# A mixer kernel in which ScalarE, rather than SyncE, issues the restacking transfers of the first two bfloat16 parts of delta*u

## The edit

In the mixer's main loop SyncE no longer issues the transfers of parts 1 and 2, and so no longer waits there for ScalarE's casts; ScalarE waits for its own cast and issues the four transfers behind it, on its own queue. The third part stays with SyncE. The very first chunk, which is made inside the first feed-forward block, is restacked by SyncE as before. In all, 31 chunks times 2 parts times 4 transfers change their issuer.

```diff
@@ SyncE's program
                         if s - LATER[c] == CAST1:
                             keep_du(sy, b, rb % 2, cc)
-                        for part, when in enumerate((CAST1, CAST2, CAST3)):
-                            if s - LATER[c] == when:
-                                restack(sy, b, cc, part)
+
+                        if s - LATER[c] == CAST3:
+                            restack(sy, b, cc, 2)
@@ ScalarE's program
                         if s - LATER[c] == CAST1:
                             part1(act, n, (stacked[(cc + 1) % 2], 16 * 12 * chunk_turn(b, cc)))
+                            restack(act, b, cc, 0)
                         if s - LATER[c] == CAST2:
                             part2(act, n)
+                            restack(act, b, cc, 1)
```

## The program it belongs to

```python
xp = x @ x_proj_w
dt_r = xp[..., :DT_RANK]
Bm = xp[..., DT_RANK:DT_RANK + D_STATE]
Cm = xp[..., DT_RANK + D_STATE:]
delta = jax.nn.softplus(dt_r @ dt_proj_w + dt_proj_b)      # [8, 1024, 512]
...
dA = jnp.exp(delta[..., None] * A[None, None])             # 16 states per channel
dBu = delta[..., None] * Bm[:, :, None, :] * u[..., None]
def step(h, inp):
    dA_t, dBu_t, c_t = inp
    h = dA_t * h + dBu_t
    y = jnp.einsum('bdn,bn->bd', h, c_t)
    return (h, y)
```

## Where the time went without the edit

| what | value |
|---|---|
| time, median of 3 runs | 3015.64 us (3014.89 to 3017.74) |
| the profiled execution's own time | 3019.54 us |
| its span | 3017.5 us |
| busy over the span | PE 2603.8, DVE 2580.2, POOL 2267.3, ACT 1774.3 us |
| busy in the 1760 us from 640 to 2400 (mixer) | DVE 1653.69, POOL 1572.70, PE 1436.78, ACT 1217.82 us |
| DMA in that stretch | 16 engines 86% busy, 206 GB/s |
| granted TensorE clock in that stretch | 0.85 |

### Its profile

One profiled execution on the slowest core, in us unless ns is written; L12 is line 12 of the kernel. 1 busy time (PEld: TensorE's weight loads), 2 busy tenths in 40 slices (PEclk: granted clock), 3 DMA queues, 4 the chain that ended last, 5 costly groups with the idle time before them and its releaser, 6 DMA issues. The chain is left out here.

```text
span 3017.5 us, 31522 instructions
## 1 busy us (share of the span) xinstructions
PE 2603.8 (86%) x10147; PEld 1366.2 (45%) x10147; DVE 2580.2 (86%) x2461; ACT 1774.3 (59%) x2351; POOL 2267.3 (75%) x1342
## 2 busy tenths in 40 slices
PE   4999999968878878878878878878877669999999
PEld 2666657634324424424424424424412126666666
DVE  7888875559999999999999999999999977777776
ACT  3554444456766767767767767767765534444443
POOL 4766664249989989989889989989899955555552
PEclk9999999978979979979979979979967679999999
DMA  3111111048898898898888898898888940110100
GB/s 112 32 53 42 53 49 36 22 124 207 196 218 202 202 220 200 204 219 201 203 218 200 201 221 197 203 222 199 203 213 194 227 127 25 36 36 28 35 28 22
DMA packets 183587, 424.66 MB, mean 141 GB/s; under 512 B 23952, under 2 KB 91472, under 8 KB 183184
## 3 DMA queue, kind: packets, MB, share of 16 engines
q1 hardware_dynamic: 164544, 402.19, 54.3%
q10 hardware_dynamic: 18896, 20.65, 2.4%
HBM read 341.88 MB, written 55.71 MB: 132 GB/s over the span
## 5 line engine op out<-in xcount | busy, mean ns | idle before, releaser
L1569 POOL TENSOR_TENSOR mix_scan<-mix_scan,mix_bc 128x1024 f32<-128x1024 f32 x512 | 1199.7, 2358 | 182.5 <-DVE mix_scan L1666 182.1
L1666 DVE TENSOR_TENSOR_SCAN mix_scan<-mix_decay,ps_all 128x1024 f32<-128x1024 f32 x512 | 1165.3, 2283 | 77.0 <-ACT mix_decay L1619 34.1
L974 PE MATMUL ps_all<-ffn_w_gate_up,ffn_xT 128*128 128x512 f32 (+1 forms) x1536 | 651.4, 561 | 14.0 <-DVE ffn_h L624 9.6
L1619 ACT ACTIVATE mix_decay<-mix_decay,mix_a_neg 128x1024 f32<-128x1024 f32 x512 | 576.1, 1143 | 121.0 <-DMA mix_decay<-delta_rows 119.3
L1734 PE MATMUL ps_all<-mix_stack,mix_sel 96*128 96x512 bf16 x896 | 320.1, 445 | 316.2 <-DVE mix_scan L1666 304.4
L1676 DVE TENSOR_TENSOR ps_all<-ps_all,mix_bc 128x1024 f32<-128x1024 f32 x448 | 541.1, 1208 | 25.1 <-PE ps_all L1734 25.0
L974 PEld LDWEIGHTS ps_all<-ffn_w_gate_up,ffn_xT 128*128 128x128 f32 x1536 | 277.7, 191 | 244.8 <-issue 199.9
L1734 PEld LDWEIGHTS ps_all<-mix_stack,mix_sel 96*128 96x128 bf16 x896 | 69.6, 103 | 601.5 <-DVE mix_scan L1666 410.3
L832 POOL TENSOR_TENSOR ffn_h_scaled<-ffn_h,ffn_h_recip 128x1408 f32<-128x1408 f32 x62 | 163.4, 2636 | 231.9 <-ACT ffn_h_recip L940 231.9
L624 DVE TENSOR_TENSOR ffn_h<-ffn_silu_gate,ps_all 128x704 f32<-128x704 f32 x128 | 113.6, 888 | 261.8 <-ACT ffn_silu_gate L883 257.9
L1702 PE MATMUL ps_all<-mix_scan,mix_red 128*32 128x512 f32 x2032 | 329.0, 729 | 0.3 <-POOL mix_scan L1569 0.3
(11 more groups left out here) (145 smaller groups left out, 3866.6 us busy)
## 6 DMA issues: line engine op xcount, KB each, us to landing
mix_decay<-delta_rows SPq DMA_DIRECT2D x512, 512.0 KB, 9.7
mix_dbu_aside<-delta_u_rows SPq DMA_DIRECT2D x64, 512.0 KB, 12.2
mix_stack<-mix_parts SPq DMA_DIRECT2D x384, 64.0 KB, 2.2
delta_rows<-mix_delta SPq DMA_DIRECT2D x32, 512.0 KB, 3.1
ffn_x<-_attn_hidden_states_dram SPq DMA_DIRECT2D x32, 256.0 KB, 2.9
after_ffn<-ffn_y SPq DMA_DIRECT2D x32, 256.0 KB, 3.0
normed_ffn<-ffn_y_normed SPq DMA_DIRECT2D x32, 256.0 KB, 3.0
mix_x_tokens<-normed_ffn SPq DMA_DIRECT2D x32, 256.0 KB, 12.7
```

The source lines that it names most:

```text
L974: ins = M(psG[:, lo:hi], xT[:, j % 2, (t * KX + k) * P:(t * KX + k + 1) * P], wgu[:, k, lo:hi], start=(k == 0), stop=(k == KX - 1))
L1569: G.tensor_tensor(wt, wt, bc[r % 2][:, 1, :], ALU.mult).then_inc(hc_done, 1)
L1619: A.activation(da[:, at % SPREADS, :], da[:, at % SPREADS, :], ACT.Exp, scale=const.aneg[:, qi:qi + 1]).then_inc(exp_done, 1)
L1666: V.tensor_tensor_scan(w[:, slot % RING, :], da[:, slot % SPREADS, :], ps_du[:, slot % 2, :], 0.0, ALU.mult, ALU.add).then_inc(scan_done, 1)
```

## A guess before measuring

VectorE was taken to set the mixer's pace. ScalarE's issues adding 5 to 15 us, less 3 to 10 us from earlier spreads, summed to about +3 us: 3018 us, range 3003 to 3036 us.

## Timing with the edit

The edit cost 1.2% of the run time.

| | before | after |
|---|---|---|
| time, median | 3016.69 us (3014.89 to 3017.96, 4 runs) | 3054.82 us (3052.89 to 3057.13, 4 runs) |
| ratio, with its 95% interval | 1 | 1.0121 (1.0109 to 1.0133) |
| span of the profiled execution | 3017.5 us | 3054.4 us |
| busy over the span, DVE / ACT | 2580.2 / 1774.3 us | 2580.9 / 1772.3 us |
| 640 to 2400 us, DVE busy | 1653.69 us | 1617.50 us |

A forecast was written before the change was run, and what follows sets the result against it.

The forecast's parts named there:

- What bounds the kernel: In the mixer VectorE sets the pace, busy 1653.69 of 1760 us; at most some 30 us to win.
- What an issue costs: ScalarE issues 62 groups of four transfers in the mixer, each costing 1.6 to 2.45 us, 100 to 150 us in all.
- How much of it reaches VectorE: One or two places in each of 8 sequences, with some late drains of PSUM, add 5 to 15 us.
- The place it named: Exponential behind the second cast: 1.6 to 2.45 us later, it ends 0.3 to 1.2 us after its scan's start.
- the late drains: Some late drains of PSUM hold up TensorE; no size of their own, counted within the +5 to +15 us.
- What is given back: SyncE skips two cast waits, so delta's spreads go out 2.5 us or more earlier; VectorE gains 3 to 10 us.
- the case for the other side: Late spreads cause most of VectorE's 29.7 us behind exponentials; earlier issue removes 15 us, ScalarE's issues are absorbed: 3000 us.

## Afterwards

### Why the prediction was wrong

The main cause of the measured outcome: in each sequence, behind ScalarE's second bfloat16 cast, waiting for its own cast and issuing four transfers delayed ScalarE by 2.7 us (the next exponential started 3.65 us after the cast's start, 0.97 us before the change), and at two places in a sequence VectorE had no slack for that. One of the two made most of the loss: there TensorE's next matmuls wait for a SiLU drain of PSUM that stands behind this cast in ScalarE's order, and VectorE waits for matmuls behind those. With the group issued three slots later in that one chunk, and all 62 groups on ScalarE, the kernel took 3023.15 us (ratio 1.0015, against 1.0121 for the change). With the group at the other place issued one slot later besides, the kernel took 3020.34 us against 3018.97 us for the kernel before, instead of 3054.82 us.

The prediction was 3018 us with a range of 3003 to 3036 us and "no change" as the likeliest outcome; it came out at 3054.82 us, 1.21% slower. Step by step:

1. What bounds the kernel. The prediction said that VectorE sets the pace and that only its idle time counts. That was right: its busy time stayed (2580.2 and 2580.9 us), and its waits for the exponential and for the replication grew by 14.3 and 23.4 us, 37.7 us against a span that grew by 36.9 us.

2. What an issue costs. The prediction took 1.6 to 2.45 us for four transfers, 100 to 150 us in all. The rows show 2.44 to 2.80 us of issue at the places read and 143 us of ScalarE idle behind issues. The sum was right; the lower end of the single cost was not. It came from a single store of 256 KB that ScalarE issued in 0.39 us, taken four times. Four of these transfers in a row took 2.38 us (0.51, 0.61 and 1.26) even where ScalarE had other work beside them.

3. How much of it reaches VectorE: the step that failed. The prediction had one or two places per sequence with 0.3 to 1.2 us each, "with some late drains of PSUM that hold up TensorE", 5 to 15 us together. The place it named, the exponential behind the second cast, made stalls of 1.5 to 1.7 us in seven sequences, 10.9 us, which is within the 5 to 15 us. Each was longer than forecast: at the place it had read, the exponential came 2.85 us later behind the cast (4.06 us after its start, 1.21 us before the change), not 1.6 to 2.45 us. The term that failed is the one named without a price, the late drains, and it made twice that: the drains with SiLU came 2.7 us later, TensorE's output product waited 2.8 us for their PSUM bank, and the replication behind the product came late, with stalls of 2.2 to 5.1 us in seven sequences, 23.1 us. The trace of before had all that this needs. In it the output product starts 0.65 us after the first of these drains does, and TensorE has been busy until 0.1 us before, so it follows the drain with next to no slack; and the replication follows the product in TensorE's order. I read ScalarE's slack only against the scan (exponential to scan) and never against TensorE.

   That ScalarE's delay does this by itself was shown with the kernel before, all transfers on SyncE, and 2.1 us of copies on ScalarE behind each cast, which nobody reads: 3043.66 us, ratio 1.0088. That it hangs on the place and not on the number was shown by moving one part at a time: with only the first part's transfers on ScalarE the kernel took 3020.78 us (ratio 1.0008), with only the second part's 3048.18 us (1.0115). The later landing of transfers on ScalarE's queue (6.0 against 2.0 us in the median) is not the cause of the loss: with the two costly groups moved away it was still 6.0 us, and the loss was gone. It is real, though, and when the second group was issued four slots later throughout, it came too late for the next chunk and the kernel took 3151.59 us.

4. What is given back: the other term that failed. The prediction took off 3 to 10 us for spreads of delta that go out earlier, which brought its sum to 3 us. The spreads did go out earlier, and ScalarE's wait for them fell from 119.3 to 49.2 us. VectorE got none of it that can be measured: where the two costly groups were moved away, ScalarE's wait for spreads was 56.8 us and the time was still that of the kernel before (ratio 1.0006, 0.9996 to 1.0015). The likely reason is that ScalarE waits there with the exponential two slots ahead of its scan. With that the case for the other side, 3000 us because most of VectorE's wait for exponentials comes from late spreads, is refuted too: of that wait, 34.1 us before, about 24 us are 13 stalls of 1.7 to 1.9 us behind exponentials that follow a table load of ScalarE. Only two stalls, 3.7 us at the mixer's first slot and 4.4 us near its end, stand behind a late spread, and the change left them at 3.7 and 3.6 us.

   The Trainium skill, "DMA: Bandwidth & Descriptors", section "Issuing engines are not separate DMA queues", says that DMAs run on the same 16 engines whichever engine starts them, and that starting them from several saves only the sequencer's time to initiate them. The traces agree: the mixer moved 206 GB/s before, and 206 GB/s again with all 62 groups on ScalarE and the two costly ones moved, and the issue time changed hands, 2.45 us for a group on SyncE and 2.44 to 2.80 us on ScalarE. The landing did not stay the same: 2.2 us in the median for all of these transfers before, 6.0 us after for those on ScalarE's queue.

### What to carry to other kernels

Moving the issue of a transfer to the engine that produced its data removes a wait from an idle engine and puts one on a busy one: the producer has to wait out its own instruction and then stands still for the issue. Before that, follow the delay through everything that the producer feeds in order, drains of PSUM above all, since the engine behind them may hold up work that has nothing to do with the moved transfer. If the busy engine must issue, put the issue a few instructions behind the producer, where nothing is left to wait for and its queue is full, and check that the landing still has its slack. A wait that shrinks on an engine with slack (by 70 us here) is worth nothing. And stalls do not add up: removing seven of 1.5 to 1.7 us gave back 2.8 us, because others took their place.

### What the runs showed of the hardware that was not expected

An issue from ScalarE does not always cost ScalarE its time. Behind a wait for its own cast, four transfers left the engine idle for 2.5 to 2.9 us in 51 of 54 cases, and for 3.4 to 3.7 us in the other three. With the cast long done, in the run with two groups moved, four issues that took from 1431.25 to 1433.70 us overlapped with a SiLU drain, a SiLU of 1.06 us and a table load, with no idle time in between. One slot behind the cast, in the other chunk, they overlapped in part and left 1.29 us idle. In that run ScalarE still stood idle behind issues for 106 us (61.7, 36.6 and 8.1 us in front of three lines), and the kernel lost no time by it that can be measured.

The Trainium skill, "Advanced Engine Details and Errata", section "Sequencer Loop", describes a sequencer that pushes engine instructions into a queue, executes control instructions itself, and can read and queue other engine instructions meanwhile. The overlap agrees with it. Behind the wait for the cast there was none: the next instruction started only when the fourth issue was over.

The size of the large stall depended on TensorE's clock. In four of the seven sequences it was 2.23 or 2.24 us, in the others 5.12, 5.14 and 3.92 us, for the same instructions. The 5 us from the start of TensorE's output product in the first three sequences that have it (the columns are window, its length, then busy time with count for PE, PEld, DVE, ACT and POOL, the granted clock, DMA share and GB/s):

```profile
984.00:989.00 5.00, 4.79 (x22) 4.07 (x23) 2.94 (x2) 4.19 (x6) 5.00 (x3) 1.00 0.61 161
1212.00:1217.00 5.00, 4.88 (x12) 3.91 (x13) 2.85 (x2) 3.93 (x5) 5.00 (x3) 0.50 0.65 151
1444.00:1449.00 5.00, 4.81 (x11) 3.87 (x12) 2.92 (x2) 4.00 (x5) 5.00 (x3) 0.50 0.54 150
```

In the first TensorE had the full 2.4 GHz and ran 22 matmuls; in the other two it was granted 0.50, which is 1.2 GHz, and ran 12 and 11. In all three it had stood still for 2.8 to 3.0 us behind the SiLU drain; before the change its waits there were 1.0 us at most. In the third case the granted clock was 1.00 in the first 1.8 us of the pause and 0.54 in its last microsecond; in the first case it was 1.00 throughout. Against 2.23 us the three slow cases cost 2.89, 2.91 and 1.69 us more, 7.5 of the 38 us. The Trainium skill, "TensorE: Matmul & The Clock Gate", section "What's actually happening", names the same two levels, 1.2 and 2.4 GHz, and says that the throttled state is the default and that activity releases it; the two levels seen here agree. What decides which of the equal pauses costs the clock is not shown by these traces.
